# Both tile tables of a routed two-layer kernel made by VectorE in columns and spread by TensorE

## The chip, the core and the metric

The kernel runs on one core of a Trainium2 chip. The metric is device time in microseconds (us), from the start to the end of one execution; lower is better. Engines are named as in the profile: PE is TensorE (PEld its weight loads), DVE is VectorE, ACT is ScalarE, POOL is GpSimd, SP is SyncE, which here only issues DMAs.

## The reference

The input x is 8 batches of 512 rows of 128 numbers. The first layer is linear attention with a Fourier feature map; the second is a mixture of 8 experts, of which each row uses two.

```python
q, k, v = (x @ W.T + b).reshape(B, L, 16, 8)              # for Wq, Wk, Wv
phi(t)  = concat(cos(t @ proj / sqrt(8)), sin(t @ proj / sqrt(8))) / sqrt(128)
kv      = einsum('blhm,blhd->bhmd', phi(k), v)
att     = einsum('blhm,bhmd->blhd', phi(q), kv).reshape(B, L, 128) @ Wo.T + bo
x1      = layernorm(x + att)
route   = softmax(x1 @ Wr + br)                           # 8 experts
routed  = route kept at its top 2, divided by their sum
h       = relu(x1 @ W1[e] + b1[e])                        # 128 -> 512
y       = sum over e of routed[e] * (h @ W2[e] + b2[e])   # 512 -> 128
out     = layernorm(x1 + y)
```

## The kernel before, in words

The attention goes batch by batch (b = 0 to 7), each in 16 units of 128 x 1024 angles (u = 0 to 15, eight of the k side and then eight of the q side). In each unit PE makes angles (line 540 or 544), DVE rounds them to whole turns (line 1027), PE takes the turns off (line 553), ACT makes two sines (lines 830 and 831), and DVE or POOL squares the second (line 1035 or 1378; POOL has units 1, 3, 4, 6, 8, 10 and 12). PE then sums the k side into kv (line 573) and multiplies the q side with it (`out_product`, line 608). All orders are written out by hand: each engine has its own list of steps, `body(b, ph)`, in which a piece is hung to a number of u. Semaphores are the only links, and each engine works through its list in order, so that a piece that waits holds all that stands behind it on its engine.

Routing lags the attention by one batch. While batch b is in work, PE makes the logits of batch b - 1 at u = 9 (line 635), DVE finds the largest and their numbers at u = 10 (`largest`, `which`, lines 1086 and 1092), and POOL turns them into picks at u = 11 (`chosen`, lines 1481 to 1494). At u = 12 PE counts the picks (`ranks`, lines 645 to 650), in front of the angles of u = 13; DVE takes the ranks and moves `base`, the next free row of each expert; POOL multiplies out the slots and at u = 14 and 15 sends the rows with indirect DMAs to `routed_dram`, ordered by expert (`send_rows`, line 1509). For batch 7 these pieces are hung between the expert tiles.

The experts then go over 72 tiles of 128 routed rows (n = 0 to 71). For each, SP loads the rows (line 433), PE turns them (line 745), does `first_layer` (line 756) and `second_layer` (line 765); DVE copies the turned rows (`x_evac_tile`, line 1266), applies `relu` (line 1274) and makes the output (line 1311); ACT copies the expert's weights to a ring (line 901); POOL, and in some tiles DVE, adds the bias; POOL sends the result row by row to `expert_dram` (line 1540). PE's order in step n is first_layer(n), second_layer(n - 1), turn of n + 2. DVE's is relu(n), output(n - 1), table pieces, x_evac_tile(n + 2).

Which expert and which row a tile has is in a table, `tab_row` and `tab_e` (and `e_w` for DVE), that SP and ACT read into registers eight entries at a time. It is made twice. The first table, for tiles 0 to 39, uses the counts of the first six batches and is made by POOL in batch 7 at u = 5, 6, 8, 9 and 10 (lines 1398 to 1452): the whole tiles of each expert, their running sum in three shifted additions, a cube of 40 tiles by 8 experts that says which expert has ended before which tile, and halving additions over the experts. The second, for tiles 40 to 71, uses all counts and is made by DVE in tiles 27, 29, 31 and 32 (lines 1150 to 1205), in the same way with reductions. `rchain` and `chain` are a semaphore round trip after an instruction. In both, all 128 partitions compute the same. SP waits for `tab_ok` 2 before the first table is read and for 4 before the second (lines 422 and 444), ACT likewise (lines 878 and 924).

## Time and profile before

| what | value |
|---|---|
| median of 3 runs | 551.01 us (549.35 to 555.29) |
| the profiled execution's own time | 549.31 us |
| span in the trace | 547.5 us |
| mean granted clock of TensorE | 0.957 |
| busy: PE, PEld, DVE, ACT, POOL | 474.4, 294.1, 428.6, 410.0, 413.6 us |

The span runs from the first to the last instruction; busy time is a sum over the whole span. The granted clock is a share of the upper level (2.4 GHz); 0.50 is the lower level (1.2 GHz). Idle time is shown in front of the instruction that ends it, with the instruction or transfer that released it.

### The profile page before, as it was taken

The page shows a single profiled execution, that of the slowest core. Times are in us where ns is not written, and L with a number is a line of the kernel's source. Part 1 is how long each engine was busy: PE and PEld are TensorE (multiplying, and loading weights), DVE is VectorE, ACT ScalarE, POOL GpSimd, SP SyncE. Part 2 cuts the span into 40 slices and gives each one's busy share as a digit, 9 for nine tenths or more (in the row PEclk, how much of TensorE's full clock was granted, in tenths as well). Part 3 has the DMA queues.
Part 4 walks back from the last instruction along what each step waited for, and adds up shares of the span by engine and source line. Part 5 has one row for each costly group of instructions (what it writes and reads, how often), then busy time and mean ns, then how long its engine had stood idle before and what let it go on. Part 6 is the DMA issues. An engine that isn't in the chain of part 4 may idle for free. (4 is left out here: it accounts for less than half of the span.)

```text
span 547.5 us, 12618 instructions
## 1 busy us (share of the span) xinstructions
PE 474.4 (87%) x4206; PEld 294.1 (54%) x4206; DVE 428.6 (78%) x910; ACT 410.0 (75%) x538; POOL 413.6 (76%) x476
## 2 busy tenths in 40 slices
PE   6798889999999999999999989697999599999900
PEld 3343344444444444344444444257999499999900
DVE  6779978988988988988988888576677577777655
ACT  2686669789789789789789688396686277777517
POOL 2279549879879879879879889865776667768746
PEclk9899989999999999999999999799999889999965
DMA  3584504605804704604504400031222223222175
GB/s 96 169 235 138 145 1 137 194 20 144 207 18 132 201 17 142 188 21 136 155 21 131 126 22 1 5 91 50 70 61 69 59 85 95 79 61 70 35 260 211
DMA packets 44477, 56.06 MB, mean 102 GB/s; under 512 B 8795, under 2 KB 31557, under 8 KB 44413
## 3 DMA queue, kind: packets, MB, share of 16 engines
q1 hardware_dynamic: 39493, 45.86, 29.8%
q0 software_dynamic: 4352, 9.02, 5.0%
q8 instruction: 34, 0.56, 0.4%
q10 hardware_dynamic: 568, 0.38, 0.2%
q14 instruction: 30, 0.25, 0.2%
HBM read 37.22 MB, written 18.00 MB: 101 GB/s over the span
## 5 line engine op out<-in xcount | busy, mean ns | idle before, releaser
L1027 DVE TENSOR_SCALAR turns<-ang 128x1024 f16<-128x1024 f32 x128 | 155.5, 1217 | 45.8 <-PE ang L544 23.9
L830 ACT ACTIVATE feats<-ang 128x1024 f32<-128x1024 f32 x128 | 131.7, 1029 | 63.6 <-PE ang L553 60.2
L1378 POOL TENSOR_TENSOR feats<-feats 128x1024 f32<-128x1024 f32 x56 | 107.0, 1911 | 48.7 <-ACT feats L831 48.4
L831 ACT ACTIVATE feats<-ang 128x1024 f32<-128x1024 f32 x128 | 131.5, 1027 | 0.0
L1035 DVE TENSOR_TENSOR feats<-feats 128x1024 f32<-128x1024 f32 x72 | 102.5, 1423 | 1.3 <-ACT feats L831 0.7
L901 ACT ACTIVATE feats<-experts 128x1156 f32 x72 | 83.5, 1159 | 20.4 <-issue 10.8
L1509 POOL DMA_INDIRECT routed_dram<-rows_s,slots x64 | 76.7, 1199 | 19.8 <-issue 18.3
L1540 POOL DMA_INDIRECT expert_dram<-feats x72 | 70.8, 983 | 26.7 <-DVE feats L1311 13.1
L553 PE MATMUL ang<-turns,negi 128*128 128x512 f16 x256 | 78.3, 387 | 12.0 <-DVE turns L1027 10.3
L756 PE MATMUL ang<-feats 128*128 128x128 f32 x576 | 78.6, 280 | 7.5 <-DVE feats L1266 5.3
L765 PE MATMUL ang<-feats 128*128 128x128 f32 x576 | 77.6, 279 | 4.4 <-DVE feats L1274 3.9
L756 PEld LDWEIGHTS ang<-feats 128*128 128x128 f32 x576 | 71.6, 196 | 9.9 <-DVE feats L1266 6.4
L765 PEld LDWEIGHTS ang<-feats 128*128 128x128 f32 x576 | 71.3, 195 | 5.0 <-DVE feats L1274 4.3
L573 PE MATMUL misc<-feats,v_pad 128*32 128x256 f32 x1024 | 70.3, 394 | 0.0
L1274 DVE TENSOR_TENSOR feats<-ang,feats 128x512 f32<-128x512 f32 x72 | 49.7, 690 | 26.0 <-PE ang L756 11.9
L608 PE MATMUL misc<-feats,kv_pad 128*32 128x512 f32 x512 | 68.0, 617 | 0.6
L540 PEld LDWEIGHTS ang<-proj_stk,stk 72*128 72x128 bf16 x512 | 31.2, 99 | 34.3 <-issue 32.4
L573 PEld LDWEIGHTS misc<-feats,v_pad 128*32 128x32 f32 x1024 | 27.2, 111 | 40.5 <-issue 29.3
L919 ACT ACTIVATE feats<-feats 128x128 f32<-128x128 f32 x72 | 28.3, 393 | 18.5 <-DVE feats L1320 12.4
L540 PE MATMUL ang<-proj_stk,stk 72*128 72x128 bf16 x512 | 40.4, 223 | 2.0 <-ACT stk L869 1.4
L553 PEld LDWEIGHTS ang<-turns,negi 128*128 128x128 f16 x256 | 21.6, 99 | 32.3 <-DVE turns L1027 16.6
L544 PE MATMUL ang<-stk,proj_stk 72*128 72x512 bf16 x128 | 38.9, 385 | 0.0
(190 smaller groups left out, 587.8 us busy)
## 6 DMA issues: line engine op xcount, KB each, us to landing
stk<-parts_dram SPq DMA_DIRECT2D x189, 96.0 KB
parts_dram<-parts SPq DMA_DIRECT2D x16, 384.0 KB, 3.8
feats<-routed_dram SPq DMA_DIRECT2D x72, 65.5 KB
feats<-expert_dram SPq DMA_DIRECT2D x16, 256.0 KB, 5.4
x_all<-attn_x SPq DMA_DIRECT2D x8, 256.0 KB, 4.8
experts<-ffn_W SPq DMA_DIRECT2D x8, 256.0 KB
out<-feats SPq DMA_DIRECT2D x8, 256.0 KB, 2.0
x_in<-attn_x SPq DMA_DIRECT2D x7, 256.0 KB
```

The costliest lines, as they stand in the source:

```text
L540: mm = pe.matmul(a[:, at:at + FEAT], stk[:, 0, hg, g, tok:tok + P], proj_stk[:, :], start=(g == 0), stop=False, skip_group_check=True)
L553: mm = pe.matmul(ang[:, slot(ph, u), t * 512:(t + 1) * 512], negi[:, :], turns[:, u % 2, t * 512:(t + 1) * 512], start=False, stop=True, s ...
L573: mm = pe.matmul(misc[32 * g:32 * g + 32, 0, 0:2 * FEAT].rearrange("p (a m) -> p a m", a=2), v_pad[:, 2 * half + t, g, hg * PADH:(hg + 1) ...
L756: mm = pe.matmul(h_bank[r % 2][:, j * P:(j + 1) * P], w_now[:, r % W_RING, j * P:(j + 1) * P], xgT[:, r % 2, :], start=True, stop=True)
L765: mm = pe.matmul(y_bank[r % 2][:, 0:P], hidT[:, r % 2, j * P:(j + 1) * P], w_now[:, r % W_RING, AT_W2 + j * P:AT_W2 + (j + 1) * P], start= ...
L830: act.activation(f[:, 0, :], a, ACT.Sin, scale=TWO_PI)
L831: act.activation(f[:, 1, :], a, ACT.Sin, scale=TWO_PI / 2).then_inc(s["sines"], 1)
L901: act.activation(w_now[:, r % W_RING, :], experts[:, bass.ds(x_e, 1), :].rearrange("p a n -> p (a n)"), ACT.Copy)\
L1027: dve.tensor_scalar(turns[:, u % 2, :], ang[:, slot(ph, u), :], MAGIC, -MAGIC, ALU.add, ALU.add)\
L1035: dve.tensor_tensor(f, f, f, ALU.mult).then_inc(s["sq_v"], 1)
L1378: pool.tensor_tensor(f, f, f, ALU.mult).then_inc(s["sq_p"], 1)
L1509: pool.indirect_dma_start(routed_dram, bass.IndirectOffsetOnAxis(slots[:, k, t:t + 1], 0), rows_s[:, t, :], None).then_inc(s["scattered"], 16)
```

## The change

The tables lie in columns: partition i is tile i. A constant column `tile_col` holds the tile's number (one more small load at the start). DVE makes the running sum over the experts with one scan instruction, compares it in each partition with the tile's number and sums the result along the way (`accum_out`), which gives the expert of the tile; a second such instruction gives where its expert began. A few operations on columns of one element give the first row. PE then spreads the two columns over all partitions as rows: it multiplies the column, repeated 128 times, with the identity (`table_turn`, two f32 products into PSUM), and DVE takes them from there into the three tables. The first table is so made by DVE in batch 7 at u = 5, 7 and 10 and by PE at u = 9, in front of the logits; POOL's pieces for it are gone. The second is made by DVE in tiles 27, 28 and 31 and by PE in tile 30, in front of second_layer; a piece of it that needs the early counts alone (`early_used`) is hung to tile 7.

```diff
@@ SP
+                             (tile_col[0:N_TILES, :], c_tile.unsqueeze(1)),
@@ PE
+            def table_turn(k, n, o, *free):
+
+                pe.wait_ge(s["cols_ok"], k + 1)
+                if free:
+                    wait(pe, *free)
+                for i, col in enumerate((e_col, row_col)):
+                    mm = pe.matmul(o[:, P + i * P:P + i * P + n], col[0:n, :].broadcast_to([n, P]), ident[0:n, 0:n],
+                                   start=True, stop=True, skip_group_check=True)
+                mm.then_inc(s["cols_mm"], 1)
...
+                    if last and u == 9:
+                        table_turn(0, EARLY_TILES, misc[:, 1, :], "xr_ev", 1, b, 0)
                     if u == 9 and not first:
                         logits(b - 1, "xr_ev", 1, b, 0)
...
+                    if n == 30:
+                        table_turn(1, late_n, misc[:, 0, :])
@@ DVE (in place of counted, summed, ended_by, begun, late_ends, late_starts and the long late_table)
+            def early_counts():
+
+                dve.wait_ge(s["split"], 6 * BATCH)
+                dve.wait_ge(s["based"], EARLY_BATCHES)
+                dve.memset(ones_e, 1.0)
+                dve.memset(used, 0.0)
+                dve.tensor_scalar(ceil_at, base_0[:, :], -1.0 / P, MAGIC_LAST, ALU.mult, ALU.add)
+                rchain(dve.tensor_scalar(floor_at, base_0[:, :], -1.0 / P, -MAGIC_LAST, ALU.mult, ALU.add))
+                rchain(dve.scalar_tensor_tensor(out=cnt, in0=base[:, :], scalar=1.0 / P, in1=floor_at,
+                                                op0=ALU.mult, op1=ALU.add))
+                rchain(dve.tensor_scalar(full, cnt, MAGIC, -MAGIC, ALU.add, ALU.add))
+                rchain(dve.tensor_tensor_scan(cum, ones_e, full, 0.0, ALU.mult, ALU.add))
+
+            def place(n, sums, steps):
+
+                rchain(dve.tensor_scalar(ended[0:n, :], sums[0:n, :], tile_col[0:n, :], None, ALU.is_le, ALU.add,
+                                         accum_out=e_col[0:n, :]))
+                rchain(dve.scalar_tensor_tensor(out=gone[0:n, :], in0=ended[0:n, :], scalar=1.0, in1=steps[0:n, :],
+                                                op0=ALU.mult, op1=ALU.mult, accum_out=start_col[0:n, :]))
+
+            def early_places():
+
+                n = EARLY_TILES
+                place(n, cum, full)
+                rchain(dve.tensor_scalar(at_col[0:n, :], start_col[0:n, :], tile_col[0:n, :], -float(P),
+                                         ALU.subtract, ALU.mult))
+                dve.scalar_tensor_tensor(out=row_col[0:n, :], in0=e_col[0:n, :], scalar=float(REGION),
+                                         in1=at_col[0:n, :], op0=ALU.mult, op1=ALU.add).then_inc(s["cols_ok"], 1)
+
+            def take_table(k, at, n, o):
+
+                dve.wait_ge(s["cols_mm"], k + 1)
+                e_row, rows = (o[:, P + i * P:P + i * P + n] for i in range(2))
+                dve.tensor_scalar(tab_row[:, at:at + n], rows, float(EXP * REGION), None, ALU.min)
+                dve.tensor_scalar(tab_e[:, at:at + n], e_row, float(EXP - 1), None, ALU.min)
+                dve.tensor_scalar(e_w[:, at:at + n], e_row, float(EXP - 1), None, ALU.min).then_inc(s["tab_ok"], 2)
+
+            def early_table():
+
+                dve.tensor_scalar(spare_f, tile_no[:, :], float(P), None, ALU.mult)
+                take_table(0, 0, EARLY_TILES, misc[:, 1, :])
+
+            def early_used():
+
+                rchain(dve.tensor_tensor(gone, full, cum, ALU.subtract))
+                rchain(dve.tensor_scalar(gone, gone, float(EARLY_TILES), 0.0, ALU.add, ALU.max))
+                rchain(dve.tensor_tensor(used[:, 0:EXP], gone, full, ALU.min))
 
             def late_counts():
 
-                dve.wait_ge(s["tab_ok"], 2)
                 dve.wait_ge(s["based"], BATCH)
                 dve.tensor_copy(ends_u[:, :], base[:, :]).then_inc(s["pads_at"], 1)
...
+                rchain(dve.scalar_tensor_tensor(out=cnt, in0=base[:, :], scalar=1.0 / P, in1=ceil_at,
+                                                op0=ALU.mult, op1=ALU.add))
+                rchain(dve.tensor_scalar(whole, cnt, MAGIC, -MAGIC, ALU.add, ALU.add))
+                dve.tensor_tensor(gain, whole, used[:, 1:EXP + 1], ALU.subtract)
+                rchain(dve.tensor_tensor(late, whole, used[:, 0:EXP], ALU.subtract))
+                rchain(dve.tensor_tensor_scan(late_cum, ones_e, late, 0.0, ALU.mult, ALU.add))
+
+            def late_places():
+
+                n = late_n
+                dve.wait_ge(s["cols_mm"], 1)
+                place(n, late_cum, gain)
+                dve.tensor_scalar(from_col[0:n, :], e_col[0:n, :], float(REGION), None, ALU.mult)
+                rchain(dve.scalar_tensor_tensor(out=at_col[0:n, :], in0=start_col[0:n, :], scalar=tile_col[0:n, :],
+                                                in1=used[0:n, 0:1], op0=ALU.subtract, op1=ALU.subtract))
+                dve.scalar_tensor_tensor(out=row_col[0:n, :], in0=at_col[0:n, :], scalar=-float(P),
+                                         in1=from_col[0:n, :], op0=ALU.mult, op1=ALU.add).then_inc(s["cols_ok"], 1)
 
             def late_table():
 
...
+                take_table(1, EARLY_TILES, late_n, misc[:, 0, :])
...
+            EARLY_TABLE = ((5, early_counts), (7, early_places), (10, early_table))
...
-            LATE_TABLE = ((27, late_counts), (29, late_ends), (31, late_starts), (32, late_table))
+            LATE_TABLE = ((7, early_used), (27, late_counts), (28, late_places), (31, late_table))
@@ POOL
-            EARLY_TABLE = ((5, early_counts), (6, early_sums), (8, early_ends), (9, early_starts), (10, early_table))
```

## Rows read from the trace of the kernel before

**Rows 1.** The page, part 1: busy us, share of the span, instructions.

```profile
PE 474.4 (87%) x4206; PEld 294.1 (54%) x4206; DVE 428.6 (78%) x910; ACT 410.0 (75%) x538; POOL 413.6 (76%) x476
```

**Rows 2.** Stretches: length, busy of PE, PEld, DVE, ACT, POOL, granted clock, DMA.

```profile
343.00:347.50 4.50, 0.00 (x1) 0.01 (x1) 1.75 (x2) 0.62 (x1) 3.84 (x14) 0.88 0.00 0
347.50:353.10 5.60, 5.60 (x28) 1.24 (x28) 3.37 (x7) 1.94 (x2) 5.20 (x7) 0.50 0.00 0
...
434.80:442.60 7.80, 6.87 (x36) 6.63 (x35) 5.38 (x20) 4.07 (x7) 4.92 (x5) 0.56 0.21 57
```

**Rows 3.** Waits, 310 to 362 us: total us, times, longest.

```profile
PE misc L645 <- POOL picks L1490: 4.5, 1, 4.5
```

**Rows 4.** Timeline of POOL, batch 7: start, duration, instruction, idle before and releaser.

```profile
340.64 1.89 POOL L1378 TENSOR_TENSOR feats<-feats 128x1024 f32<-128x1024 f32 x1
342.62 1.18 POOL L1443 TENSOR_SCALAR qk_f<-qk_f 128x40 f32<-128x40 f32 x1
...
345.93 0.19 POOL L1481 CAST pick_no<-idx 128x8 f32<-128x8 uint32 x1
...
347.19 0.25 POOL L1490 TENSOR_TENSOR picks<-hot 128x32 f16<-128x32 f32 x1
```

**Rows 5.** Timeline of DVE, batch 7.

```profile
329.15 1.22 DVE L1027 TENSOR_SCALAR turns<-ang 128x1024 f16<-128x1024 f32 x1 [0.67 <-PE ang L540]
...
334.44 1.23 DVE L1027 TENSOR_SCALAR turns<-ang 128x1024 f16<-128x1024 f32 x1 [1.20 <-PE ang L544]
335.58 1.22 DVE L1035 TENSOR_TENSOR feats<-feats 128x1024 f32<-128x1024 f32 x1
...
339.33 0.17 DVE L1092 FIND_INDEX8 idx<-top,lg 128x8 uint32<-128x8 f32 x1
...
341.08 2.53 DVE L1035 TENSOR_TENSOR feats<-feats 128x1024 f32<-128x1024 f32 x1
```

**Rows 6.** Timeline of PE, from the ranks of batch 5 on (batch 6 at 347.50).

```profile
300.97 0.19 PE L645 MATMUL misc<-picks,tri 128*128 128x32 f16 x1
...
308.22 1.16 PE L488 MATMUL misc<-wT,xT 128*128 128x128 f32 x8
...
335.76 1.06 PE L635 MATMUL misc<-wr_s,xr_T 128*128 128x8 f32 x8
...
341.93 1.06 PE L587 MATMUL misc<-v_pad,minus 128*128 128x128 f32 x8
347.50 0.21 PE L645 MATMUL misc<-picks,tri 128*128 128x32 f16 x1 [4.51 <-POOL picks L1490]
...
357.20 0.60 PE L553 MATMUL ang<-turns,negi 128*128 128x512 f16 x2
```

**Rows 7.** Timeline of DVE, tiles 27 to 29.

```profile
424.30 0.17 DVE L1177 CAST ends_u<-base 128x8 uint32<-128x8 f32 x1
424.37 0.16 DVE L1150 TENSOR_TENSOR qk_f<-base 128x8 f32<-128x8 f32 x1
424.57 0.17 DVE L1151 TENSOR_SCALAR qk_f<-qk_f 128x8 f32<-128x8 f32 x1
...
426.55 0.29 DVE L1266 COPY feats<-ang 128x128 f32<-128x128 f32 x1
...
433.07 0.69 DVE L1274 TENSOR_TENSOR feats<-ang,feats 128x512 f32<-128x512 f32 x1 [4.97 <-remote]
```

**Rows 8.** Timeline of PE, tiles 29 to 34.

```profile
426.90 1.16 PE L756 MATMUL ang<-feats 128*128 128x128 f32 x8 [1.65 <-issue]
...
433.82 1.16 PE L765 MATMUL ang<-feats 128*128 128x128 f32 x8 [3.87 <-DVE feats L1274]
...
436.01 2.07 PE L756 MATMUL ang<-feats 128*128 128x128 f32 x8 [0.93 <-DVE feats L1266]
...
445.93 1.16 PE L756 MATMUL ang<-feats 128*128 128x128 f32 x8 [0.70 <-DVE feats L1266]
```

**Rows 9.** Timeline of POOL: the last indirect send of batch 7's rows.

```profile
442.78 0.96 POOL L1509 DMA_INDIRECT routed_dram<-rows_s,slots  x1 [0.30 <-issue]
```

More of the change, by code:

```diff
@@ L46 @@
 KV_LAST = [5, 5, 6, 7, 8, 9, 10, 11]
-N_WLOADS = 12
+N_WLOADS = 13
 N_SETUP = 8
@@ L130, in build @@
         tile_no = sb("tile_no", [P, N_TILES])
+        tile_col = sb("tile_col", [P, 1])
         tri = sb("tri", [P, P], F16)
@@ L207, in cut @@
             return tflat[:, table_at[0] - n:table_at[0]]
-        ended = cut(EARLY_TILES * EXP).rearrange("p (i e) -> p i e", i=EARLY_TILES)
-        tiles_f = cut(8 * EXP).rearrange("p (k e) -> p k e", k=8)
-        e_f, start_f, row_f = (cut(EARLY_TILES) for _ in range(3))
+        tiles_f = cut(12 * EXP).rearrange("p (k e) -> p k e", k=12)
+        used = cut(EXP + 1)
+        cols = cut(6)
         e_w, spare_f = (cut(N_TILES) for _ in range(2))
-        tree = cut(EARLY_TILES * 4).rearrange("p (i k) -> p i k", i=EARLY_TILES)
         tab_row, tab_e = (cut(N_TILES).bitcast(U32) for _ in range(2))
-        cnt, full, cum_a, cum_b, used, whole, gain, first_at = (tiles_f[:, k, :] for k in range(8))
+        ones_e, floor_at, ceil_at, cnt, full, cum, ended, gone, whole, late, late_cum, gain = \
+            (tiles_f[:, k, :] for k in range(12))
+        e_col, start_col, from_col, at_col, row_col, spare_col = (cols[:, k:k + 1] for k in range(6))
         bias_part = (xT[:, :], x_in[:, :, :].rearrange("p t d -> p (t d)"))
@@ L297, in build @@
         tile8 = [P, LT, EXP]
+        late_n = N_TILES - EARLY_TILES
         def over(v, shape):
@@ L1160, in ended_by @@
-            def ended_by(n, ends):
-                cube = [P, n, EXP]
-                rchain(dve.tensor_tensor(ended[:, 0:n, :], over(tile_no[:, 0:n].unsqueeze(2), cube),
-                                         over(ends.unsqueeze(1), cube), ALU.is_ge))
-            def begun(n, steps):
-                cube = [P, n, EXP]
-                rchain(dve.tensor_reduce(e_f[:, 0:n], ended[:, 0:n, :], AX.X, ALU.add))
-                rchain(dve.tensor_tensor(ended[:, 0:n, :], ended[:, 0:n, :], over(steps.unsqueeze(1), cube), ALU.mult))
-                rchain(dve.tensor_reduce(start_f[:, 0:n], ended[:, 0:n, :], AX.X, ALU.add))
+            def early_counts():
[9 more added lines that the diff above has]
+                rchain(dve.tensor_tensor_scan(cum, ones_e, full, 0.0, ALU.mult, ALU.add))
@@ L1179, in late_counts @@
-                rchain(dve.tensor_tensor(full, whole, used, ALU.subtract))
-                dve.tensor_copy(gain[:, EXP - 1:EXP], whole[:, EXP - 1:EXP])
-                rchain(dve.tensor_tensor(gain[:, 0:EXP - 1], whole[:, 0:EXP - 1], used[:, 1:EXP], ALU.subtract))
-                summed(full, cum_a, cum_b)
-            def late_ends():
-                ended_by(late_n, cum_a)
-                rchain(dve.tensor_scalar(first_at, used, float(P), None, ALU.mult))
-            def late_starts():
-                begun(late_n, gain)
@@ L1236, in body @@
                             piece(b - 1)
+                    for step, piece in (EARLY_TABLE if last else ()):
+                        if u == step:
+                            piece()
                     if u == 1 and not last:
@@ L1406, in early_sums @@
-            def early_sums():
-                for dst, prev, d in ((cum_a, full, 1), (cum_b, cum_a, 2), (cum_a, cum_b, 4)):
-                    pool.tensor_copy(dst[:, 0:d], prev[:, 0:d])
-                    chain(pool.tensor_tensor(dst[:, d:EXP], prev[:, d:EXP], prev[:, 0:EXP - d], ALU.add))
-            def early_ends():
-                n, cube = EARLY_TILES, [P, EARLY_TILES, EXP]
-                pool.tensor_scalar(used, cum_a, -float(n), 0.0, ALU.add, ALU.max)
-                chain(pool.tensor_tensor(ended[:, :, :], over(tile_no[:, 0:n].unsqueeze(2), cube),
-                                         over(cum_a.unsqueeze(1), cube), ALU.subtract))
-                chain(pool.tensor_scalar(ended[:, :, :], ended[:, :, :], 0.0, None, ALU.is_ge))
-                pool.tensor_tensor(used, full, used, ALU.subtract)
-                chain(pool.tensor_tensor(tree[:, :, 0:4], ended[:, :, 0:4], ended[:, :, 4:EXP], ALU.add))
-                chain(pool.tensor_tensor(ended[:, :, :], ended[:, :, :], over(full.unsqueeze(1), cube), ALU.mult))
@@ L1423, in halved @@
-            def halved(dst):
-                pool.tensor_tensor(tree[:, :, 0:2], tree[:, :, 0:2], tree[:, :, 2:4], ALU.add)\
-                    .then_inc(s["et_half"], 1)
-                n_half[0] += 1
-                pool.wait_ge(s["et_half"], n_half[0])
-                chain(pool.tensor_tensor(dst.unsqueeze(2), tree[:, :, 0:1], tree[:, :, 1:2], ALU.add))
-            n_half = [0]
-            def early_starts():
-                halved(e_f)
-                pool.tensor_scalar(used, used, 0.0, None, ALU.max)
-                chain(pool.tensor_tensor(tree[:, :, 0:4], ended[:, :, 0:4], ended[:, :, 4:EXP], ALU.add))
-                halved(start_f)
@@ L1461, in body @@
                         rsqrt(1, b - 1, 0)
-                    for step, piece in (EARLY_TABLE if last else ()):
-                        if u == step:
-                            piece()
                     if u in (7, 9) and not last:
```

46 lines of the change are left out of this document (2 added, 44 removed).

## The prediction

> **What bounds the kernel now.** I read the sums by stretch first, then the waits of the last attention batch (b = 7, 310 to 360 us), then the timelines of the engines there and around tiles 27 to 34, where the change works.
>
> Over the whole span TensorE is the busiest engine, at 87%, with VectorE at 78% and GpSimd at 76% [rows 1]. An average of this kind prices nothing here: a table is made once, so what matters is who waits while it is made. The stretch from 343.0 to 347.5 us answers that for the first table: TensorE is busy for 0.00 of 4.50 us, GpSimd for 3.84. In the next 5.6 us TensorE works at a granted clock of 0.50, its lower level of 1.2 GHz [rows 2]. The longest wait of TensorE in this batch is 4.5 us, once, for GpSimd's picks [rows 3].
>
> The GpSimd timeline says why the picks are late. A square ends at 342.53, the piece early_table starts at 342.62, and `chosen`, which makes the picks, starts at 345.93, right behind it, and ends its fourth step at 347.44 [rows 4]. What `chosen` waits for from VectorE, the indices of batch 6, was ready at 339.50 [rows 5]. So for 6.4 us GpSimd itself was the reason, with a square and the table ahead of `chosen`. TensorE ended its last work before the ranks at 342.99 and began the ranks at 347.50 [rows 6]. A batch before, with no table on GpSimd, the ranks began at 300.97 with no idle time in front, and the stretch from the ranks to the end of out_product step (1, 1) took 308.22 - 300.97 = 7.25 us. In the last batch the same work took 357.20 - 347.50 = 9.70 us [rows 6], at the halved clock.
>
> The second table lies on VectorE, between the tiles. There the reader should look at TensorE's idle time in front of first_layer, which waits for VectorE's copy x_evac_tile, queued behind the table piece: 1.65 us behind late_counts, 0.93 behind late_ends, 0.70 behind late_table [rows 8]. In the middle of it stands a different gap, 3.87 us on TensorE, because relu waited 4.97 us for something that the trace puts to no engine ("remote") [rows 7, 8]. No table piece runs in that gap. The clock is at 0.56 on the mean in the 7.8 us behind it [rows 2].
>
> **The change part by part.**
>
> *First table leaves GpSimd.* Everything between the square that ends at 342.53 and `chosen` goes, and so do the table pieces before that square, so `chosen` should start when its indices come, about 339.6. Its four steps up to the picks took 1.5 us here [rows 4] and end then at about 341.1; even at double that, at 342.6, they are in time for 342.99. The wait is worth 347.50 - 342.99 = 4.51 us. With no such idle time I expect the upper clock, as in the batch before, and the same 7.25 us to the end of out_product: 9.70 - 7.25 = 2.45 us more. What comes behind (the first tiles' loads, released by that out_product; the last sines; the weights' copies) is a chain that starts from this work and moves with it. Next late would be VectorE's indices, about 1.5 us of slack off; TensorE's own work bounds before that. Relief of GpSimd elsewhere in b = 7 I cost at nothing: no other TensorE wait for a square of GpSimd shows there.
>
> *First turn on TensorE.* Two f32 products. The nearest row is the logits product, 8 matmul records in 1.06 us [rows 6]; with two records for each f32 product, the turn is 4, so 0.5 us. TensorE is the bound there, so all of it counts. The wait for the columns costs nothing if VectorE has them by the time TensorE reaches the logits, 335.76; they are placed four steps ahead in VectorE's order, at about 332.5, some 3 us earlier.
>
> *First table on VectorE.* Small operations there start 0.20 us apart where one waits for the other and 0.07 us apart where not [rows 7]. early_counts is 3 at 0.07 and 4 at 0.20 = 1.0 us; early_places 3 at 0.20 and one at 0.07, and something for two accumulations; early_table four of 0.1. Together 2.3 us. A scan and an accumulated sum do not appear in the trace: from below 0.07 us each, the cheapest small step; from above 0.29 each, what the copy of 128 elements took [rows 7]. I take 0.20, the row of a chained step on 8 elements. VectorE sat idle 0.67 and 1.20 us in front of its rounds in that stretch, waiting for TensorE [rows 5]; that cover takes 1.87 of the 2.3. I count 0.4 us as lost (none, if the rest finds cover too, to 0.8 with four or five such steps at the upper end).
>
> The trace shows no accumulated sum, so it does not say how many instructions one is. The Trainium skill (VectorE: DVE Perf Modes, section "Two Vector instructions with no wait between them") counts an operation that writes out its accumulator as two, the main one and an accumulator read; by it, four operations would have four more instructions, about 0.3 us at the 0.07 step, and the sum would end 0.2 us higher.
>
> *Second table on VectorE.* late_counts holds the tiles for 426.55 - 424.30 = 2.25 us [rows 7]. The new one has six operations, two of them unchained: 0.07 x 2 + 0.20 x 4 = 0.95 us, 1.3 less, and I take 1.25 of the 1.65 us idle time as gone. late_ends, late_starts and the long late_table go too; late_places (0.9 us, one tile later than late_counts, where VectorE is still behind) and three reads of PSUM (0.4 us) come in. Of 0.93 + 0.70 I take 1.33 as gone. Together 2.6 us (none, if GpSimd's sends or the unexplained gap set the pace there, to 3.3). The second turn is another 0.5 us on TensorE. Its columns are made two tiles ahead of it in VectorE's order and its result is read a tile later, so neither engine should stand for the other. early_used, three chained operations in tile 7, is 0.6 us on VectorE; at the share that late_counts cost TensorE (1.65 of 2.25) it would be 0.4; a short piece finds cover more easily, so I count 0.2 (none to 0.4).
>
> *Edits at nothing.* One more constant load at the start (72 single elements; the first reader comes a batch later). late_counts loses a wait long satisfied. SP reads the second table and then waits for the last batch's scattered rows, the last of which is sent at 442.78 [rows 9], so an earlier table starts no load earlier by itself.
>
> **Sum:** -4.51 - 2.45 + 0.5 + 0.4 - 2.6 + 0.5 + 0.2 = -8.0 us. Against the profiled execution's own time of 549.31 this is 541.3. That execution stands 1.7 us under the median shown, 551.01, and at the lowest of the three, so a median after should lie between 541.3 and 543.0: I say **542.0**.
>
> **The rivals.**
>
> *VectorE becomes the late one in b = 7.* For it: GpSimd's square now falls at another time, and two-operand work of both engines at once is slow: the square of VectorE at 341.08 took 2.53 us beside one of GpSimd, another 1.22 alone [rows 5]. If square 9 meets GpSimd's square 10, the next round is 1.3 us late, together with the uncovered part of the 2.3 us up to 3 us on TensorE. Against: in the batch before, with GpSimd in the same order, the ranks found no gap. The gain falls to about 5: 544.5. With the late gain missing as well it is 547. The Trainium skill (GPSIMD Engine Reference, section on its specifications) has the SBUF interfaces of GpSimd shared with VectorE, with contention for VectorE instructions with two SBUF inputs; the row agrees.
>
> *The second table gives nothing.* In tiles 27 to 34 GpSimd issues two indirect sends for each tile, and results must have left before the next targets. If that pace holds, faster table pieces only wait elsewhere: 2.6 us come back, 544.0 on the profiled run and up to 546.
>
> *The unexplained gap goes too.* If the 3.87 us and the slow 7.8 us behind it hang on the table pieces or on their moment, up to 3.9 + 2.8 more are gained, less some 1 to 2 for GpSimd's sends: about 536. For it: the gap comes within 2 us of late_counts. Against: nothing in the table is queued between x_evac_tile and the relu that waits.
>
> *Slower.* TensorE meets `table_turn` in order and stands until the columns come. If scans and accumulated sums cost several us in all, so that early_places ends later than 335.76 by more than the whole gain of 8 us, TensorE's wait comes back at this place, with the lower clock behind it. It decides from about 3 us over my sum for VectorE, and it needs 11 us for no gain and 17 for 1% slower, 557. No VectorE operation on 8 elements in these rows comes near it.
>
> *The change does not free the picks.* `chosen` could be held by something else and only look as though by the table. The indices at 339.50 speak against it; then 549.
>
> **How the numbers follow.** Forecast 0.60 (both gains, 538 to 545). VectorE late or second table without gain 0.21 (544 to 548). Gap gone as well 0.12 (534 to 538). Picks not freed 0.03 (549). Slower 0.04. The range 535 to 547 leaves out half of the last tail below and the two bad cases. A measurement of this kernel can tell about 1% from no change, that is 545.5 here. Faster by over 1%: 0.60 x 0.97 + 0.12 + 0.21 x 0.35 = 0.77; slower 0.04; within 1% the rest, 0.19.
>
> **What would show it.** In the trace after: no TensorE idle time in front of the ranks of b = 7, `chosen` starting with VectorE's indices; granted clock at its upper level from there to the first tile; the ranks to out_product (1, 1) in about 7.3 us; two turns of about 0.5 us with no idle time ahead of them; idle time ahead of first_layer in tiles 29 to 34 down from 3.3 to about 0.7 us. I am wrong if the ranks still wait, if the rounds of b = 7 come late by more than 1 us, or if TensorE stands in front of a turn.

## The result and the profile of the changed kernel

The change makes the kernel slower. Its median is 557.15 us (10 runs, 554.56 to 563.28) against 551.07 (10 runs, 548.91 to 555.29) in the same comparison; the ratio is 1.010, 95% interval 1.0065 to 1.0135. The forecast was 542.0 in a range of 535 to 547. The profiled execution took 556.18 us, with a span of 554.4.

The next table splits the span at events that the timelines show: VectorE's copy of v at the start of batch 7, the first weight load of the ranks of batch 6 in it, and the first weight load of first_layer in tiles 0, 8, 28, 36, 43 and 71. The last two columns are two executions of an experiment told below, which changes nothing but the words (of 4 bytes) at which the tables lie.

| stretch, us | before | changed | tables moved | again |
|---|---|---|---|---|
| start to batch 7 | 309.41 | 308.16 | 308.80 | 307.86 |
| to the ranks | 38.08 | 35.96 | 36.56 | 35.98 |
| to tile 0 | 15.90 | 15.87 | 13.75 | 13.76 |
| tiles 0 to 8 | 18.41 | 19.72 | 19.21 | 19.21 |
| tiles 8 to 28 | 40.55 | 44.42 | 40.55 | 42.78 |
| tiles 28 to 36 | 27.36 | 27.53 | 26.70 | 26.81 |
| tiles 36 to 43 | 13.27 | 16.50 | 14.07 | 14.96 |
| tiles 43 to 71 | 53.43 | 54.94 | 53.43 | 53.42 |
| to the end | 31.10 | 31.26 | 31.73 | 31.84 |

Between batch 7 and tile 0 the change gains 2.15 us. It then loses 10.1 us between tile 0 and tile 71, most of it in tiles 8 to 28 and 36 to 71, where the diff edits no instruction.

Two of these stretches vary between executions of the same code. The first four rounds of batch 7 (a round is one unit; it is counted here by its product that takes the turns off) take 8.1 to 10.7 us in the fifteen kernels of this case that are alike up to there, with either table. Tiles 8 to 28 take 40.6 to 43.0 us in every kernel below whose reads on ScalarE are fast, and 44.1 to 44.7 in the three where they are slow.

**The first table.** Timeline of PE in the changed kernel (start, duration, instruction, idle before), from the fourth round on:

```profile
316.23 0.60 PE L557 MATMUL ang<-turns,negi 128*128 128x512 f16 x2
...
328.20 0.60 PE L557 MATMUL ang<-turns,negi 128*128 128x512 f16 x2 [0.98 <-DVE turns L1045]
...
333.98 0.63 PE L632 MATMUL misc<-ident,rows_s 128*128 128x128 f32 x4 [1.02 <-DVE experts L1154]
...
336.56 0.63 PE L667 MATMUL misc<-ident,qk_f 40*128 40x40 f32 x4
337.12 1.06 PE L639 MATMUL misc<-wr_s,xr_T 128*128 128x8 f32 x8
...
344.24 0.18 PE L649 MATMUL misc<-picks,tri 128*128 128x32 f16 x1
...
351.75 0.61 PE L557 MATMUL ang<-turns,negi 128*128 128x512 f16 x2
```

The ranks (344.24) have no idle time ahead, where 4.51 us stood before [rows 3, 6]. The turn, 336.56 to 337.12, takes 0.56 us without a wait. From the ranks to the last product shown is 351.75 - 344.24 = 7.51 us, 9.70 before. New are two waits for VectorE of 1.0 us each. The fourth round of the kernel before is this one:

```profile
318.12 0.60 PE L553 MATMUL ang<-turns,negi 128*128 128x512 f16 x2
```

From it to the ranks were 347.50 - 318.12 = 29.4 us, and now 344.24 - 316.23 = 28.0. Both repeat: 29.4 in all four kernels of this case with the first table on GpSimd, 28.0 to 28.2 in all eleven with VectorE's pieces where the change puts them. So the first table gains 1.4 us up to the ranks; the rest of the 2.1 in the table above lies in the rounds that vary. Timelines of DVE and of POOL there:

```profile
324.42 1.52 DVE L1170 TENSOR_SCALAR qk_f<-base 128x8 f32<-128x8 f32 x1
...
326.45 0.17 DVE L1175 TENSOR_TENSOR_SCAN qk_f<-qk_f 128x8 f32<-128x8 f32 x1
...
330.92 0.21 DVE L1179 TENSOR_SCALAR_CACHE_REDUCE qk_f<-qk_f,tile_col 40x8 f32<-40x8 f32 x1
331.06 0.07 DVE L1179 DVE_READ_ACCUMULATOR qk_f<-qk_f,tile_col 40x1 f32 x1
331.17 1.60 DVE L1181 SCALAR_TENSOR_TENSOR qk_f<-qk_f 40x8 f32<-40x8 f32 x1
```

```profile
324.01 1.89 POOL L1413 TENSOR_TENSOR feats<-feats 128x1024 f32<-128x1024 f32 x1 [0.35 <-ACT feats L849]
...
330.86 1.90 POOL L1413 TENSOR_TENSOR feats<-feats 128x1024 f32<-128x1024 f32 x1 [1.99 <-ACT feats L849]
...
340.92 0.19 POOL L1450 CAST pick_no<-idx 128x8 f32<-128x8 uint32 x1 [1.35 <-DVE idx L1110]
```

The scan takes 0.17 us, an accumulated sum 0.21 and 0.07. Two operations on 8 elements take 1.52 and 1.60 us: both begin inside a square of GpSimd and end with it. The Trainium skill (GPSIMD Engine Reference, section "1. Specifications") says that GpSimd's SBUF interfaces are shared with VectorE, with contention for VectorE instructions in a two-port mode or with two SBUF inputs; the row of L1181, which has two, agrees. L1170 has one, and no run here shows its mode. `chosen` starts right behind VectorE's indices, as forecast, but these come at 340.85: VectorE is the late one in batch 7.

**The reads of the tables.** SP and ScalarE read eight entries into registers ahead of every eight tiles. The view by source line, first of the changed kernel, then of the one before (count; least, median and greatest ns; first and last start):

```profile
L316 SPq TENSOR_LOAD <-qk_f x9: 1703/1756/1887, 341.3 to 491.8; - x9
L316 ACTq TENSOR_LOAD <-qk_f x9: 1761/1877/1948, 348.8 to 505.0; - x9
```

```profile
L313 SPq TENSOR_LOAD <-qk_f x9: 439/524/741, 346.0 to 486.5; - x9
L313 ACTq TENSOR_LOAD <-qk_f x9: 548/563/748, 354.2 to 498.4; - x9
```

The same read takes three times as long. The page's parts do not show it, since register instructions are not counted as busy. It is seen as idle time put to "issue", in ScalarE's timeline of the changed kernel:

```profile
352.66 1.02 ACT L848 ACTIVATE feats<-ang 128x1024 f32<-128x1024 f32 x1 [1.95 <-issue]
...
415.32 1.17 ACT L919 ACTIVATE feats<-experts 128x1156 f32 x1 [2.64 <-issue]
```

The first is the sine behind the first read (0.75 us idle before), the second a copy of weights behind a later one. TensorE's clock falls there too: the changed kernel, then the one before, by stretches (columns as in [rows 2], the granted clock behind the brackets):

```profile
351.70:360.00 8.30, 6.65 (x41) 1.36 (x37) 4.87 (x11) 6.32 (x7) 6.57 (x6) 0.79 0.46 106
376.00:386.00 10.00, 6.26 (x41) 6.29 (x42) 4.54 (x15) 7.35 (x13) 4.73 (x8) 0.83 0.20 55
```

```profile
357.20:365.00 7.80, 6.62 (x54) 2.72 (x51) 4.81 (x11) 7.76 (x10) 6.28 (x6) 1.00 0.51 115
380.00:390.00 10.00, 8.16 (x72) 8.05 (x72) 6.70 (x23) 7.16 (x13) 5.70 (x8) 1.00 0.20 57
```

**The second table.** Timelines of DVE and PE from tile 28 on:

```profile
425.25 0.35 DVE L1215 CAST ends_u<-base 128x8 uint32<-128x8 f32 x1
...
426.37 0.29 DVE L1301 COPY feats<-ang 128x128 f32<-128x128 f32 x1
...
436.20 0.69 DVE L1309 TENSOR_TENSOR feats<-ang,feats 128x512 f32<-128x512 f32 x1 [5.40 <-remote]
```

```profile
426.71 1.16 PE L772 MATMUL ang<-feats 128*128 128x128 f32 x8 [0.41 <-DVE feats L1301]
430.86 1.47 PE L772 MATMUL ang<-feats 128*128 128x128 f32 x8 [1.98 <-issue]
...
436.95 2.07 PE L781 MATMUL ang<-feats 128*128 128x128 f32 x8 [3.63 <-DVE feats L1309]
...
463.38 1.16 PE L781 MATMUL ang<-feats 128*128 128x128 f32 x8 [2.56 <-DVE feats L1309]
```

late_counts is short, 426.37 - 425.25 = 1.12 us (2.25 before [rows 7]), and TensorE's idle time behind it falls from 1.65 to 0.41 us. But ahead of the next first layer stand 1.98 us now, so that the idle time ahead of the first layers of tiles 29 to 34 is 2.6 us and not the 0.7 forecast. The unexplained wait of relu is still there, 5.40 us against 4.97 [rows 7]. A new wait stands in the step of tile 40 (463.38), because VectorE waits for a tile's load ahead of relu:

```profile
461.88 0.17 DVE L1325 TENSOR_TENSOR feats<-feats,qk_f 128x4 f32<-128x4 f32 x1 [3.59 <-DMA feats<-routed_dram]
```

### The profile page after: what moved, and what is told of

Its sections match the earlier page's. It is cut to its first block, busy times and chain, and to the rows that moved or that the text cites. A ratio compares the mean times of both kernels' runs of the same rounds, so it can differ in the third digit from the quotient of the medians.

```text
span 554.4 us, 12613 instructions
## 1 busy us (share of the span) xinstructions
PE 478.1 (86%) x4214; PEld 296.7 (54%) x4214; DVE 428.6 (77%) x920; ACT 409.2 (74%) x538; POOL 402.0 (73%) x447
## 4 chain that ended last, share of the span: by engine, by line
PE 49%; DVE 15%; issue 13%; ACT 12%; POOL 3%; DMA 3%; SPq 2%; ACTq 2%; another core or an unknown queue 1%; DVEq 0%; POOLq 0%
PE misc L577 8%; PE misc L612 7%; PE ang L557 7%; DVE turns L1045 6%; PE ang L781 4%; DVE feats L1053 4%; PE ang L772 4%; PE ang L548 4%; PE ang L544 4%; ACT feats L919 3%; PE misc L486 2%; ACT rows_s L868 2%; ACTq L316 2%; PE misc L639 1%; PE misc L492 1%
## 5 line engine op out<-in xcount | busy, mean ns | idle before, releaser
L772 PE MATMUL ang<-feats 128*128 128x128 f32 x576 | 79.0, 281 | 9.5 <-issue 6.7
L781 PE MATMUL ang<-feats 128*128 128x128 f32 x576 | 79.0, 282 | 8.4 <-DVE feats L1309 7.4
L1309 DVE TENSOR_TENSOR feats<-ang,feats 128x512 f32<-128x512 f32 x72 | 49.7, 690 | 35.0 <-PE ang L772 22.3
L1489 POOL TENSOR_TENSOR feats<-feats 128x128 f32<-128x128 f32 x57 | 25.0, 438 | 24.8 <-issue 16.9
L937 ACT ACTIVATE feats<-feats 128x128 f32<-128x128 f32 x72 | 28.3, 393 | 18.7 <-DVE feats L1355 12.3
```

The lines of the kernel that those rows point to most:

```text
L772: mm = pe.matmul(h_bank[r % 2][:, j * P:(j + 1) * P], w_now[:, r % W_RING, j * P:(j + 1) * P], xgT[:, r % 2, :], start=True, stop=True)
L781: mm = pe.matmul(y_bank[r % 2][:, 0:P], hidT[:, r % 2, j * P:(j + 1) * P], w_now[:, r % W_RING, AT_W2 + j * P:AT_W2 + (j + 1) * P], start= ...
```

## The experiments

**Where the tables lie.** The diff repacks the scratch tile qk_f: the rows' table moves from word 808 to 255, the experts' from 880 to 327. Three kernels move them, and a probe measures the read by itself.

```
         cols = cut(6)                              # changed kernel: tables at 255, 327
+        cut(1)                                     # e1_aligned: 256, 328
+        cut(5)                                     # e3_after_half, instead: 260, 332
         e_w, spare_f = (cut(N_TILES) for _ in range(2))

         tree = cut(EARLY_TILES * 4)...             # kernel before: 808, 880
+        cut(7)                                     # e2_before_shifted: 815, 887
         tab_row, tab_e = (cut(N_TILES).bitcast(U32) for _ in range(2))
```

The probe p1_loads computes nothing of the reference; SP and ScalarE read from a zeroed tile.

> The changed kernel with one unused word cut ahead of the tables, so that both begin at a multiple of 8 words in their tile (256 and 328 in place of 255 and 327). Theory A (a register read of 8 entries is slow where it does not begin at a multiple of 8 words): each of the 18 reads falls from 1.8 to about 0.55 us, the 1.25 us steps at tiles 8, 16, 24 and so on go, and the time is 542 to 549. Theory B (the reads are slow for another reason, such as that VectorE wrote the tables from PSUM, or the loss is in the added products and VectorE's pieces): reads stay at 1.8 us or the time stays at 556 to 558.

> The kernel before with 7 unused words cut ahead of its tables (815 and 887 in place of 808 and 880), nothing else. Theory A: its reads rise from 0.55 to about 1.8 us and it gets slower by 6 to 12 us, 557 to 563. Theory B: reads stay at 0.55 us and the time at 551.

> The changed kernel with 5 unused words cut, so that both tables begin 4 words past a multiple of 8 (260 and 332). Theory A in its strict form (the read has to begin at a multiple of 8 words): reads about 1.8 us and 555 to 558. In a loose form (a multiple of 4 words is enough): reads about 0.55 us and 542 to 549. Theory B: as the changed kernel, 556 to 558.

> Leaves the whole computation out: it copies x to the output and reads registers from a zeroed tile, on SP from words 256 to 271 with 8 entries each, from word 320 with 1 to 8 entries and from word 327 with 1, 2, 4 and 8; on ACT from words 512, 513, 516, 519, 520 and 528 with 8 entries. Theory A: 8 entries from a multiple of 8 words take about 0.55 us on both engines and from any other word about 1.8 us; one entry costs the same from anywhere. Theory B: all reads of 8 entries take the same time.

Measured: 0.9949 of before (0.9922 to 0.9976) at 256 and 328, 0.9916 (0.9876 to 0.9957) at 260 and 332, and 1.0143 (1.0087 to 1.0200) for the kernel before with shifted tables, whose reads take what the changed kernel's do (e1_aligned's median, 549.58 us, lies just above the 542 to 549 expected):

```profile
L314 SPq TENSOR_LOAD <-qk_f x9: 1592/1735/1887, 345.4 to 497.4; - x9
L314 ACTq TENSOR_LOAD <-qk_f x9: 1747/1870/2047, 353.6 to 510.5; - x9
```

In the probe, eight entries took SP 0.53 us from words 260, 264 and 268 (0.73 for 256, the very first read) and 1.66 to 1.70 us from each of the twelve words between; ScalarE took 0.55 and 1.76. Four of its reads, by source line, and the rest beside them:

```profile
L44 SPq TENSOR_LOAD <-table x1: 533/533/533, 18.5 to 18.5; - x1
...
L44 SPq TENSOR_LOAD <-table x1: 304/304/304, 63.3 to 63.3; - x1
...
L44 SPq TENSOR_LOAD <-table x1: 271/271/271, 74.3 to 74.3; - x1
...
L44 SPq TENSOR_LOAD <-table x1: 1666/1666/1666, 77.8 to 77.8; - x1
```

| entries | 1 | 2 | 3 | 4 | 5 | 6 | 7 | 8 |
|---|---|---|---|---|---|---|---|---|
| from word 320, ns | 277 | 481 | 663 | 304 | 546 | 732 | 921 | 527 |
| from word 327, ns | 271 | 475 | | 862 | | | | 1666 |

In a read from a multiple of four words, each four entries cost about what one costs; every other entry costs about 0.2 us. The read of eight from word 327 holds the words 328 to 331 and gains nothing by it. The words are the whole difference between the changed kernel and one that is faster than before, and they do the same harm to the kernel before. By its own interval 260 is as good as 256, so a multiple of eight words is not needed.

**Through which engine.** Each table misplaced alone, in the kernel with 260 and 332:

```
-        tab_row, tab_e = (cut(N_TILES).bitcast(U32) for _ in range(2))
+        tab_row = cut(N_TILES).bitcast(U32)        # a_act: 260    a_sp: cut(7) ahead, 267
+        tab_e = cut(N_TILES).bitcast(U32)          # a_act: cut(7) ahead, 339    a_sp: cut(1) ahead, 340
```

> The changed kernel with the rows' table (read by SP) at word 260 and the experts' table (read by ScalarE) at word 339, which is 3 over a multiple of 4. Theory (the slow reads cost through ScalarE, which copies weights for three quarters of the tile time and reads before the first copy of every eight): ScalarE's nine reads take 1.7 to 1.9 us, SP's 0.4 to 0.75; 1.003 to 1.015 of before, near the changed kernel's own 1.01. Rival (the cost comes through SP, whose reads stand ahead of the tiles' loads): 0.990 to 0.996.

> The same with the rows' table at word 267 (3 over a multiple of 4) and the experts' table at word 340. SP's reads of the table take 1.6 to 1.9 us, ScalarE's 0.55 to 0.75. Theory (through ScalarE): 0.990 to 0.996, because the loads are eight tiles ahead; at most the first tile starts 1 us later. Rival (through SP): 1.003 to 1.015.

```profile
L320 SPq TENSOR_LOAD <-qk_f x9: 185/525/743, 343.1 to 494.0; - x9
L320 ACTq TENSOR_LOAD <-qk_f x9: 1743/1875/1947, 350.6 to 507.2; - x9
```

These rows are from a_act, where the reads of ScalarE alone are slow. It took 1.0082 of before (1.0039 to 1.0126); a_sp, where the reads of SP alone are slow, took 0.9949 (0.9903 to 0.9995). So the loss comes through ScalarE, which reads ahead of the first copy of weights of every eight; SP's loads lie eight tiles ahead, and its slow reads cost nothing that these runs show.

**One table at a time.**

```
m_early: changed kernel, tables at 632/704, before's late_counts, late_ends, late_starts, late_table; no second turn
m_late:  kernel before, tables at 808/880, its GpSimd pieces, after's late_counts, late_places, take_table, second turn
```

> First table in columns on VectorE as in the change, second table by the pieces of the kernel before, both tables read from words that are multiples of 8. Theory (the second table's new form is worth nothing, because tiles 27 to 34 are paced by something else): as the changed kernel with its tables moved, 0.990 to 0.995 of before, and the first layers of tiles 28 to 41 lie 37 to 38.5 us apart as they do before (36.8) and with the new second table (37.0 and 38.6). Rival (the second table is worth the 2.1 us of the prediction): 0.995 to 0.999.

> First table by GpSimd as before, second table in columns on VectorE, tables read from words that are multiples of 8 as before. Theory (second table worth nothing): 0.998 to 1.003 of before; tile 0 starts where it does before. Rival (2.1 us): 0.994 to 0.997. The unexplained wait of relu near tile 29 stays by both.

m_early: 0.9964 (0.9935 to 0.9994); m_late: 1.0010 (0.9970 to 1.0050). The second table alone gives nothing. In m_early tiles 28 to 43 took 28.20 + 13.27 = 41.5 us, in m_late 27.09 + 15.10 = 42.2 (before: 40.6). The interval of m_early reaches into both of its forecasts: the times alone do not separate it from the kernel with both new tables.

**VectorE in batch 7.** Three other places for the early pieces, to keep their small operations from GpSimd's squares:

```
f_moved: EARLY_TABLE = ((1, early_counts), (2, early_places), (10, early_table))
f_first: EARLY_TABLE = ((1, early_counts), (1, early_places), (10, early_table))
```

> The changed kernel with its tables at words 260 and 332, and early_counts and early_places moved from steps 5 and 7 of the last batch to steps 1 and 2, where GpSimd squares nothing. Theory (two small VectorE operations that met a square of GpSimd took 1.6 to 1.7 us instead of 0.16 and cost TensorE two waits of 1.0 us): both waits and both long operations are gone, tile 0 starts 1.5 to 2 us earlier than without the move, 0.986 to 0.990 of before. Rival (those waits have another cause, or the operations are as long anywhere): the waits stay, 0.990 to 0.995.

> Tables at words 260 and 332, early_counts and early_places both at step 1 of the last batch, before the first square that GpSimd makes in it. Theory (of VectorE's small operations only those that meet a square of GpSimd are long): every small operation takes 0.25 us or less, no wait of TensorE of 1 us or more for a round or for bias_add, 0.985 to 0.990 of before. Rival (VectorE has no room at step 1, and the rounds of steps 2 and 3 come late instead): a wait of 1 us or more in front of the round's product, 0.990 to 0.996.

f_moved: 0.9939 (0.9898 to 0.9980), f_first: 0.9875 (0.9829 to 0.9921). In f_moved early_counts is short, but early_places meets the square of step 3 again, and TensorE waits longer; DVE, then PE:

```profile
325.45 1.60 DVE L1182 SCALAR_TENSOR_TENSOR qk_f<-qk_f 40x8 f32<-40x8 f32 x1
```

```profile
328.70 0.60 PE L558 MATMUL ang<-turns,negi 128*128 128x512 f16 x2 [2.34 <-DVE turns L1046]
```

In f_first no small operation is over 0.38 us. Now VectorE's own square, behind them, falls on GpSimd's:

```profile
322.15 2.71 DVE L1054 TENSOR_TENSOR feats<-feats 128x1024 f32<-128x1024 f32 x1
```

TensorE waits 1.0 us for the round behind it. Both the theory and its rival had a part: the small operations are short where no square runs, but VectorE has little room. From the fourth round to the ranks f_first takes 25.3 us, 4.0 less than before, as does f_zero_pads below. But their first four rounds, where the pieces now lie, took 10.7 and 11.2 us, at the slow end of 8.1 to 10.7 in the other kernels, and no run tells the pieces' part from that spread.

**What sets the pace in tiles 28 to 36.** GpSimd issues two indirect sends per tile there. q_after and q_paced leave the sends of the results of tiles 24 to 31 out (part of the output is then not computed, rows of x stand in its place); s_spread puts the sends of the last batch's rows farther apart.

```
q_after:  results' sends skipped for i = 3         q_paced: the same, but their waits (y_e, y_at_ok) kept
s_spread: SENDS_AT = (27, 29, 31, 33, 35, 37, 38, 39), adds up to tile 39 on VectorE
```

> The changed kernel with its tables at words 260 and 332; GpSimd leaves out the sends of the results of tiles 24 to 31, so that it issues one indirect send for each of the tiles 27 to 34 instead of two (the rows that are read back in their place are filled early from x). Theory (the sends set the pace there, and the late signals come from them): first layers of tiles 28 to 36 lie 16 to 19 us apart instead of 26.7, and no wait of relu is over 1 us. Rival (the sends do not matter): the relu of tile 29 or 30 still waits 3 to 5 us, and the stretch stays above 23 us. In between (pace gone, wait stays): about 20 us.

> Tables at words 260 and 332; the eight sends of the last batch's rows go out in steps 27, 29, 31, 33, 35, 37, 38 and 39 instead of 27 to 34, and VectorE adds for tiles up to 39. Theory (TensorE's signals come late while GpSimd issues a run of indirect sends): relu and output wait less than 1 us in tiles 28 to 36, whose first layers lie 16 to 20 us apart instead of 26.7; what it costs shows at tile 40, whose load waits for the last send, 3 to 8 us. Rival (the late signals have another cause): the wait of 3 to 5 us near tile 29 stays.

> As the kernel that leaves out the sends of the results of tiles 24 to 31, but GpSimd still waits for each of these results, so that its sends of the last batch's rows go out one for each tile and not one right behind the other. Theory (TensorE's signals come late while indirect sends follow each other without a pause): sends 1.9 us apart, no wait of relu or output over 1.5 us in tiles 28 to 36, whose first layers lie 15.2 to 18 us apart. Rival (something else makes them late): a wait of 3 to 5 us stays near tile 29 or 30.

q_after: 24.00 us for tiles 28 to 36, with a wait of VectorE of 3.5 us for "remote": the sends of its rows now follow each other without a pause. s_spread: 23.56 us, 1.0046 (1.0009 to 1.0082), but 24.11 for tiles 36 to 43 because tile 40's load waits for the last send, and relu still waits 4.04 us; ahead of that GpSimd, which lags, had issued seven sends of both kinds in a row. q_paced: 20.50 us, longest wait of VectorE 1.77. Its POOL and DVE:

```profile
427.85 0.96 POOL L1482 DMA_INDIRECT routed_dram<-rows_s,slots  x1 [0.30 <-issue]
430.55 0.96 POOL L1482 DMA_INDIRECT routed_dram<-rows_s,slots  x1 [1.74 <-DVE feats L1350]
432.63 0.95 POOL L1482 DMA_INDIRECT routed_dram<-rows_s,slots  x1 [1.13 <-DVE feats L1350]
```

```profile
429.92 0.35 DVE L1350 SCALAR_TENSOR_TENSOR feats<-ang,feats 128x128 f32<-128x128 f32 x1 [1.55 <-PE ang L785]
...
435.22 0.35 DVE L1350 SCALAR_TENSOR_TENSOR feats<-ang,feats 128x128 f32<-128x128 f32 x1 [1.77 <-PE ang L785]
```

With pauses from the fifth send on, the long wait is gone. Each of the three shortens the stretch, so the sends set the pace in it, and the late signals come with sends in a row. 20.5 us is still above the 15.2 to 18 of the theory. Through what the sends delay TensorE's signals no run shows.

**The load of tile 40.** In the two executions with the tables moved, tiles 36 to 43 lose 0.8 and 1.7 us on before, though the reads are fast. SP writes eight pad rows between the load of tile 39 and that of tile 40.

```
x_pads (260/332), x_pads_before (before): the block "wait pads_at; read ends_u; 8 pad writes"
moved from the head of i == 5 to just ahead of load_tile(4, 5), tile 37
```

> Tables at words 260 and 332, and SP's eight writes of pad rows issued ahead of the load of tile 37 instead of behind that of tile 39. Theory (with the new second table tiles 31 to 36 end about 1 us sooner, and the chain on SP from the load of tile 39 over the pads, their landing and the table's read to the load of tile 40, 10 us, becomes late: tiles 36 to 43 lose 0.8 to 2.2 us on before): the first layers of tiles 36 to 43 lie 13.3 to 13.6 us apart, as before, and the load of tile 40 is issued 3 us or more sooner against tile 36; 0.986 to 0.992 of before. Rival (tiles 39 and 41 are late for another reason): 14 us or more apart, and no change of the time.

> The kernel before with the same move of SP's pad writes. Theory (there the load of tile 40 comes in time): tiles 36 to 43 lie 13.3 us apart with and without it, 0.997 to 1.003. Rival (the pads hold both kernels up): 0.990 to 0.997.

x_pads: 0.9873 (0.9792 to 0.9955), tiles 36 to 43 in 13.27 us; x_pads_before: 1.0013 (0.9968 to 1.0059), 13.27. The load of tile 40 is issued 2.5 us behind tile 36 in the kernel before, 2.8 to 3.8 with the tables moved, 4.4 in the changed one, and 0.2 ahead of it in x_pads. So the pads ahead of the loads cost tiles 36 to 43 time, and only with the new second table: what its shorter pieces gain is given back there. The loss does not follow the lateness of that load alone: e1_aligned, at 2.8 us, loses 1.5, and e3_after_half, at 3.8, loses 0.8.

**All mends together.**

```
f_zero_pads:  x_pads + EARLY_TABLE = ((0, early_counts), (1, early_places), (10, early_table))
f_first_pads: x_pads + the places of f_first        e3_again: as e3_after_half
```

> Tables at words 260 and 332, early_counts at step 0 and early_places at step 1 of the last batch, pads ahead of the load of tile 37. Theory (three separate losses mended: slow register reads, small operations against a square of GpSimd, the late load of tile 40): every small VectorE operation 0.25 us or less, no wait of TensorE of 1 us or more for a round, tiles 36 to 43 in 13.3 to 13.6 us; 0.980 to 0.987 of before. Rival (the second and third do not add): 0.987 to 0.993.

> All three mends together: tables at words 260 and 332, early_counts and early_places both at step 1 of the last batch, pads ahead of the load of tile 37. Theory (three separate losses): from the first round of the last batch to tile 0 about 50 us (54.0 before, 51.8 changed), tiles 36 to 43 in 13.3 us (13.3 before, 16.5 changed); 0.983 to 0.989 of before, and 2 to 3 us under the kernel with the tables moved alone. Rival (the last two are given back elsewhere): within 1 us of the kernel with the tables moved alone.

> The changed kernel with its tables at words 260 and 332 and nothing else, on the same chip as the one with all three mends: 0.990 to 0.995 of before by the two runs so far (0.9916 and 0.9949). Below 0.988, the second and third mend are worth nothing; above 0.990, they are worth the difference.

f_zero_pads: 0.9873 (0.9793 to 0.9954). In it a round still waits 1.53 us, so that part of its theory fell. f_first_pads: 0.9896 (0.9845 to 0.9947), median 547.71; e3_again beside it on the same chip: 0.9932 (0.9895 to 0.9969), 548.43. With the pads moved, tiles 36 to 43 took 13.42 and 13.41 us, against 14.96 in e3_again. The other places of the early pieces gave nothing steady: batch 7 to tile 0 took 49.7 to 52.9 us in the four kernels with them, 49.7 to 52.4 in four without (e1_aligned, e3_after_half, e3_again, x_pads). In f_first_pads VectorE's square beside GpSimd's reached 3.41 us, TensorE waited 2.30:

```profile
316.13 3.41 DVE L1055 TENSOR_TENSOR feats<-feats 128x1024 f32<-128x1024 f32 x1
```

```profile
320.73 0.60 PE L559 MATMUL ang<-turns,negi 128*128 128x512 f16 x2 [2.30 <-DVE turns L1047]
```

All three versions with moved tables and moved pads are faster than the kernel before, by 1.0 to 1.3%; among themselves, and against the tables moved alone, their intervals overlap, so the rivals "do not add" and "given back elsewhere" are not refuted.

## Why the prediction was wrong

**The step that failed** is "Edits at nothing". Its list holds the constant load, late_counts' wait and SP's waits. It does not hold the new layout of qk_f, which stands in the diff and moves both tables. That put 1.2 to 1.3 us on each of 18 register reads and, through the nine of ScalarE, took the time from 0.99 to 1.01 of before. With the tables at multiples of four words the gain is 0.5 to 0.8%, where the sum had 1.5%: other terms failed too, as follows.

**The stall of the ranks, -4.51:** right. `chosen` starts with the indices, the ranks wait for nothing.

**Turn 1, +0.5:** 0.56. **early_used, +0.2:** it runs in tile 7; the step from tile 7 to 8 is 4.82 us in the kernels with moved tables as before, so 0.

**First table on VectorE, +0.4:** mis-sized. The scan and the sums cost what was taken (0.17, and 0.28 with the read of the accumulator), but the cover was not there: two operations waited out a GpSimd square, and TensorE waited 2.0 us. From the fourth round the ranks come 1.4 us earlier, where -4.51 + 0.5 + 0.4 made 3.6; with 4.51 and 0.56 as measured, the pieces on VectorE cost 2.6 us and not 0.4. This is the first rival, but by another way than it had: not the squares of both engines met, but a small operation and a square.

**Half clock, -2.45:** right in mechanism. The upper clock holds behind the ranks, and the 9.70 us shrink by 2.19. With the tables moved the whole stretch from the ranks to tile 0 shrinks by 2.15 us. In the changed kernel it is 15.87 against 15.90: the slow first read and a new stretch near the lower clock (granted 0.61 and 0.53 from 356 to 358 and to 360 us) take it back.

**What comes behind is a chain that moves with it:** not quite. Tiles 0 to 8 take 18.9 to 19.7 us in all eleven timed kernels with the new first table and fast reads on ScalarE, and 18.4 to 18.7 in the three with the old table and fast reads; most of it is lost at tile 2. The traces point at the eight sends of batch 6's rows by GpSimd. The last of them ended 365.30 - 347.50 = 17.8 us behind the ranks in the kernel before, and ends 16.9 behind them in e3_after_half (362.34, ranks at 345.47). It comes 0.9 us earlier while tile 0 comes 2.15 us earlier, so that the sends now run on past the turn of tile 2. First the last send before, then PE, POOL and DVE of e3_after_half:

```profile
364.34 0.96 POOL L1509 DMA_INDIRECT routed_dram<-rows_s,slots  x1 [0.30 <-issue]
```

```profile
361.01 0.27 PE L762 MATMUL ang<-ident,feats 128*128 128x128 f32 x1
...
361.39 0.95 POOL L1479 DMA_INDIRECT routed_dram<-rows_s,slots  x1 [0.30 <-issue]
...
363.13 0.29 DVE L1302 COPY feats<-ang 128x128 f32<-128x128 f32 x1 [1.37 <-remote]
```

VectorE's copy of the rows that TensorE turned starts 1.85 us behind the end of the turn, and 0.8 behind the end of the last send. This is the picture of tiles 28 to 36, and it stands in all eleven (1.6 to 2.0 and 0.8 to 1.0 us). No run took these sends away, so the cause is not shown.

**Second table, -2.6 and turn 2, +0.5:** the idle time behind late_counts went as computed (1.65 to 0.41), but 1.98 us came up ahead of the next first layer, and the bound of that stretch is GpSimd's sends: tiles 28 to 36 take 26.6 to 27.7 us in the ten kernels with the new table, fast reads on ScalarE and the sends as they were, and 27.4 to 28.3 in the three without it. So it gave some 0.9 us there (27.0 against 28.0 on the mean), and 0.8 to 2.2 went at tile 40 where the pads stayed. This is the rival "the second table gives nothing", which had the right engine. **The unexplained gap** stayed, as the likeliest case had it; the rival "the unexplained gap goes too" fell.

**The rival on the slower side** (TensorE stands for table_turn) did not happen. The slower outcome came from a mechanism that no case held.

## What to carry to other kernels

Read a diff of a scratch layout as an edit of every reader of what lies in it: note the first word of each table that registers are loaded from, before and after, and price the reads. Put such tables at multiples of four words. A small operation is priced by what runs beside it, not by its elements, and a gain ahead of a chain of transfers that does not move with it ends where that chain becomes late.

## What the runs showed of the hardware

- SP's register read of eight 4-byte entries from SBUF takes 0.53 us from a word that is a multiple of four and 1.67 from any other (ScalarE's 0.55 and 1.76); one entry takes 0.27, four from a multiple of four 0.30. The Trainium skill (Runtime: NRT & Kernel Launch, section "Instruction fetch mechanics") has about 200 ns for each register of a TENSOR_LOAD, even in bulk, and speaks of the loads that a launch adds. The reads here agree with it away from multiples of four, 1666 / 8 = 208 ns; at multiples of four the measurement decides, 527 / 8 = 66 ns.
- A VectorE operation of 0.16 us takes 1.5 to 1.7 beside a GpSimd square of 1.9 (changed kernel, e3_after_half, f_moved), and VectorE's own square of 1.22 up to 3.41 (f_first_pads).
- With indirect sends 1.26 us apart, VectorE waits up to 4 us for products that TensorE's rows show as done (q_after, s_spread); with 1.1 to 2.3 us of idle time between sends from the fifth on the longest wait is 1.77 (q_paced). The cause behind it stays open.
